# Four fused transformer blocks: 32x64 score tiles, transposed initial states, VectorE sums for the first groups, and heads taken by ScalarE

### What is the reference?

```python
def reference(x, ctx, masks..., weights...):
    # L0: 16-head attention of x over [ctx, x] (128 keys), key mask, then RMSNorm + GELU MLP of width 1024
    attn = softmax(where(mask, q @ k.T / 16, -inf)); x = x + attn @ v @ out_w + out_b; ...
    # L1: RWKV-like layer: five mixed inputs, then a scan over the 64 tokens for each of 32 heads of 8 channels
    out_t = r_t @ (u * k_t v_t + s_t);  s_{t+1} = k_t v_t + w_t * s_t      # s_0 = ctx[:, 2:10], 8 x 8 per head
    # then a group norm, a gate, an output projection and a squared-ReLU channel mix
    # L2: self attention (scores * mask - 10000 * (1 - mask)), cross attention over ctx
    #     with a mask of its own per batch, and a GELU MLP of width 1024
    # L3: attention over layernorm(ctx) with a key mask, added through tanh(gate)
```

### Which lines change?

Five edits, and a new `ORDER` and `BANKS` throughout. First, in self, cross and l3 keys and queries change roles: the keys are copied for even and odd heads (`keo`) and streamed, 128 columns at a time, and the queries of a batch are weights of 32 rows by 64 columns; a score tile has partitions (batch pair member i, 64 queries) and columns (m, r, h, keys). The halves on ACT and DVE are now the keys, the one-instruction copy the queries. Second, the initial states come from HBM as rows `s0T` (8 rows at each 32nd partition) and are transposed into the bank. Third, in the first round L0's exp has no `accum_out`, its drain goes, and DVE sums. Fourth, the heads of self, cross and l3 leave PSUM by ACT (`s_heads`). Fifth, the loads: `s0T` joins ctx and cross masks under one signal `bd_loaded`; the cross masks lose their doubled copy.

```diff
 def scores():                                            # pe_attention
     if masked:
-        for j in range(PT_):
-            pe.matmul(t[j][:, :].rearrange("p (m k) -> p m k", m=CT), ones_bf[32 * j:32 * j + 1, :],
-                      L.mask3[32 * j:32 * j + 1, :].unsqueeze(1).to_broadcast([1, CT, T]), start=True, stop=False)
+        for i in range(TT):
+            for j in range(PT_):
+                pe.matmul(t[j][S * i:S * i + S, :].rearrange("p (n k) -> p n k", n=4), ones_bf[32 * j:32 * j + 1, 0:S],
+                          L.mask3[32 * j:32 * j + 1, P * i:P * i + P].unsqueeze(1).to_broadcast([1, 4, P]), start=True, stop=False)
     for m in range(CT):
-        for b in range(G):
+        for h in range(2):
             for j in range(PT_):
-                q, at = slice(32 * j, 32 * j + 32), m * T + b * S
-                ins = pe.matmul(t[j][:, at:at + S], A.qeo[q, m, b, :, :].rearrange("p r q -> p (r q)"),
-                                A.k[q, m, b * S:(b + 1) * S], start=not masked, stop=not masked or last)
+                for i in range(TT):
+                    q, b = slice(32 * j, 32 * j + 32), 2 * i + h
+                    o = t[j][S * i:S * i + S, m * T:(m + 1) * T].rearrange("p (r h k) -> p r h k", r=2, h=2)[:, :, h, :]
+                    ins = pe.matmul(o, A.q[q, m, b * S:(b + 1) * S], A.keo[q, m, b, :, :], start=not masked, stop=not masked or last)
...
 def spread_values(m, i0):                                # pe_b
...
-        pe.matmul(t[n][:, :].rearrange("p (e b t) -> p e b t", e=2, b=G)[:, :, :, 0], ident[:, :], L.s0[:, m, 2 * i:2 * i + 2, :],
-                  start=True, stop=True).then_inc(bk.full_sem((g, "spread", m, i)), 1)
+        q = slice(32 * i, 32 * i + 2 * G)
+        pe.transpose(t[n][:, :].rearrange("p (e t) -> p e t", t=S)[:, :, 0], L.s0T[q, m, :], ident[q, 32 * i:32 * i + 2 * G]).then_inc(
+            bk.full_sem((g, "spread", m, i)), 1)
...
 def v_attention(v, g, tag, A):
...
-    for c in range(2):
-        for i in range(2):
-            v_heads(v, g, tag, c, i, A.headsT[:, c, i::2, :], VALUE_BIAS[tag])
-        yield
...
 def v_a(v, g):
...
+                    if g < NL:
+                        v.tensor_reduce(L.a_den[:, u % 4, :], L.a_probs[:, u % NP_L0, :].rearrange("p (n k) -> p n k", k=P), AX_X, ALU.add)
+                        v.drain()
                     v.reciprocal(L.a_den[:, u % 4, :], L.a_den[:, u % 4, :]).then_inc(sig["den"].sem, 1)
...
+def s_heads(s, g, tag, A, c):
+    for h in range(2):
+        key = (g, tag, "heads", c, h)
+        s.wait_ge(bk.full_sem(key), bk.full_at(key))
+        src = bk.tile(key)[:, 0:2 * S].rearrange("p (b q) -> p b q", q=S)
+        bias = VALUE_BIAS[tag]
+        s.activation(A.headsT[:, c, h::2, :], src, ACT.Identity, bias=vec(bias, c) if bias else 0.0).then_inc(bk.free_sem(key), 1)
...
 def s_attention(s, g, tag, A):
     for step in range(PT_ + 2):
...
+        if step == PT_:
+            s_heads(s, g, tag, A, 0)
+            yield
...
+    s_heads(s, g, tag, A, 1)
+    yield
...
 def s_a(s, g):
...
-                        s.activation(L.a_probs[:, u % NP_L0, i * P:(i + 1) * P], t[:, i * P:(i + 1) * P], ACT.Exp, bias=L.a_nmax[:, u % 4, i:i + 1],
-                                     accum_out=L.a_den[:, u % 4, i:i + 1])
-                    s.drain().then_inc(bk.free_sem(key), 1)
+                        if g < NL:
+                            ins = s.activation(p, src, ACT.Exp, bias=shift)
+                        else:
+                            ins = s.activation(p, src, ACT.Exp, bias=shift, accum_out=L.a_den[:, u % 4, i:i + 1])
+                    if g >= NL:
+                        ins = s.drain()
+                    ins.then_inc(bk.free_sem(key), 1)
...
 sp.dma_start(L.x, x_d[g].rearrange("(t p) c -> p t c", p=P)).then_inc(sig["x_loaded"].sem, 16)      # sp_lane
+sp.dma_start(L.s0T, a["s0T"][g].rearrange("p (m k) -> p m k", m=CT)).then_inc(sig["bd_loaded"].sem, 16)
```

More of the change, by code:

```diff
@@ L379, in pe_cols, with pe_halves @@
             ins.then_inc(bk.full_sem(key), 1)
-        def pe_queries(pe, g, tag, w, x):
+        def pe_halves(pe, g, tag, what, w, x):
             L = lane(g)
@@ L385, in pe_queries @@
             for m in range(CT):
-                key = (g, tag, "q", m)
+                key = (g, tag, what, m)
                 t = pe_open(pe, key)
@@ L446, in weighted @@
                     pe.wait_ge(bk.free_sem((g, tag, "probsT", j)), bk.taken_at((g, tag, "probsT", j)))
-                keys = [(g, tag, "heads", c, i) for i in range(2)]
+                keys = [(g, tag, "heads", c, h) for h in range(2)]
                 t = [pe_open(pe, key) for key in keys]
-                for bp in range(TT):
+                for i in range(TT):
                     for r in range(2):
@@ L767, in pe_d @@
             pe.wait_ge(bk.free_sem((g, "cross", "normT")), bk.taken_at((g, "cross", "normT")))
-            pe_queries(pe, g, "cross", W["l2_q2"], x)
+            pe_cols(pe, (g, "cross", "q"), W["l2_q2"], x)
             yield
@@ L813, in v_add_rows, with v_half @@
             ins.then_inc(bk.free_sem(key), 1)
[L815 removed]
+        def v_half(v, g, tag, what, out, bias, scale):
             L = lane(g)
             sig = L.sig
[L819 removed]
+            key = (g, tag, what, 1)
             v.wait_ge(bk.full_sem(key), bk.full_at(key))
@@ L1090, in v_d @@
             x = L.x
-            v_keys(v, g, "cross", L.cross, "l2_bk2")
+            v_half(v, g, "cross", "k", L.cross.keo, "l2_bk2", par4)
             yield
@@ L1095, in v_d @@
             yield
-            v_queries(v, g, "cross", L.cross.qeo, "l2_bq2", par4)
+            v_queries(v, g, "cross", L.cross, "l2_bq2")
             yield
@@ L1110, in v_d @@
             yield
-            v_queries(v, g, "l3", L.cross.qeo, None, par4)
+            v_half(v, g, "l3", "k", L.cross.keo, None, par4)
             yield
@@ L1126, in _ @@
             v.drain()
-            for i, (name, par) in enumerate((("l0_bq", par16), ("l2_bq", par4), ("l2_bq2", par4))):
+            for i, (name, par) in enumerate((("l0_bq", par16), ("l2_bk", par4), ("l2_bk2", par4))):
                 v.tensor_scalar(qb[:, i, :], par[:, :], vec(name), None, ALU.mult)
@@ L1158, in s_normT, with s_half @@
             ins.then_inc(bk.free_sem(key), 1)
-        def s_queries(s, g, tag, qeo, bias, scale):
+        def s_half(s, g, tag, what, out, bias, scale):
             L = lane(g)
             sig = L.sig
-            key = (g, tag, "q", 0)
+            key = (g, tag, what, 0)
             s.wait_ge(bk.full_sem(key), bk.full_at(key))
@@ L1324, in s_d @@
             sig = L.sig
+            s_half(s, g, "cross", "k", L.cross.keo, 2, par4)
+            yield
             s_values(s, g, "cross", L.cross)
@@ L1329, in s_d @@
             s_normT(s, g, "cross", lambda ct: L.d_xnT[:, ct, :], "l2_ln2_s", "l2_ln2_b")
-            yield
-            s_queries(s, g, "cross", L.cross.qeo, 2, par4)
             yield
@@ L1343, in s_d @@
             yield
-            key = (g, "l3", "k")
-            s_copy(s, key, flat(L.cross.k), bk.tile(key)[:, :])
+            s_half(s, g, "l3", "k", L.cross.keo, None, par4)
             yield
@@ L1350, in s_d @@
             yield
-            s_queries(s, g, "l3", L.cross.qeo, None, par4)
+            key = (g, "l3", "q")
+            s_copy(s, key, flat(L.cross.q), bk.tile(key)[:, :])
             yield
```

162 lines of the change are left out of this document (80 added, 82 removed).

### What did one profiled run look like?

The page is one execution under the profiler, slowest core; times in us unless marked ns, Lnnn a source line. Parts: engine busy times, 40 slices in busy tenths (PEclk is TensorE's granted clock), DMA queues, the critical chain, the costliest instruction groups (busy, mean ns, idle before and its releaser), DMA issues.

```text
span 1056.1 us, 27681 instructions
## 1 busy us (share of the span) xinstructions
PE 998.5 (95%) x10976; PEld 805.9 (76%) x10976; DVE 717.6 (68%) x1575; ACT 599.9 (57%) x1460; POOL 543.0 (51%) x666
## 2 busy tenths in 40 slices
PE   7768999989999999999999999999999999999997
PEld 4556877667777778888788877767878778888886
DVE  1224236898899879597553536877899888874765
ACT  2469854324444465546887875227555554675672
POOL 0445325664566655467541436636556774664432
PEclk9958999899999999999999999999999999999999
DMA  9601110001000101001020100100010000000001
GB/s 345 249 2 27 26 25 1 2 2 25 2 2 2 33 2 33 2 24 46 12 58 13 37 2 1 48 1 2 1 27 1 2 13 2 13 2 13 13 2 43
DMA packets 28400, 30.47 MB, mean 29 GB/s; under 512 B 16560, under 2 KB 25072, under 8 KB 27632
## 3 DMA queue, kind: packets, MB, share of 16 engines
q1 hardware_dynamic: 27248, 26.85, 7.9%
q10 hardware_dynamic: 1024, 1.85, 0.5%
HBM read 26.59 MB, written 2.10 MB: 27 GB/s over the span
## 4 chain that ended last, share of the span: by engine, by line
PE 70%; DVE 10%; DVEq 5%; issue 5%; ACT 4%; POOL 3%; ACTq 1%; POOLq 1%; DMA 1%
PE bank L504 10%; PE bank L492 10%; PE bank L366 7%; PE bank L378 7%; PE bank L399 7%; PE bank L391 4%; PE bank L435 3%; PE bank L455 3%; PE bank L479 3%; PE bank L533 3%; PE bank L522 3%; DVE lane L1002 2%; DVEq L1005 2%; DVE bank L998 2%; PE bank L659 2%
## 5 line engine op out<-in xcount | busy, mean ns | idle before, releaser
L1403 POOL TENSOR_TENSOR lane<-lane 128x512 f32<-128x512 f32 x160 | 166.6, 1044 | 210.6 <-DVE lane L881 112.0
L1175 ACT COPY lane<-bank 128x512 f32<-128x512 f32 x232 | 131.3, 586 | 158.3 <-PE bank L366 91.7
L366 PE MATMUL bank<-ident,lane 128*128 128x128 f32 x896 | 136.0, 286 | 15.0 <-ACTq L1238 4.5
L366 PEld LDWEIGHTS bank<-ident,lane 128*128 128x128 f32 x896 | 105.8, 146 | 39.1 <-issue 14.9
L1472 POOL TENSOR_TENSOR lane<-lane 128x512 f32<-128x512 f32 x64 | 81.2, 1269 | 67.3 <-DVE lane L1002 66.9
L1236 ACT ACTIVATE lane<-bank,lane 128x128 f32<-128x128 f32 x256 | 90.7, 372 | 22.3 <-DVE lane L931 21.8
L879 DVE TENSOR_REDUCE lane<-lane 128x8 f32<-128x512 f32 x96 | 65.0, 677 | 30.1 <-ACT lane L1194 29.5
L1002 DVE TENSOR_TENSOR_SCAN lane<-lane,bank 128x256 f32<-128x256 f32 x128 | 80.9, 674 | 5.0 <-issue 0.4
L1143 ACT ACTIVATE lane<-lane 128x256 f32<-128x256 f32 x96 | 52.4, 594 | 49.9 <-POOL lane L1388 49.2
L1157 ACT ACTIVATE lane<-bank,vecs 128x256 f32<-128x256 f32 x112 | 55.7, 552 | 42.4 <-PE bank L366 42.1
L1194 ACT ACTIVATE lane<-lane 128x512 f32<-128x512 f32 x96 | 60.3, 634 | 19.7 <-DVE lane L861 19.4
(11 more groups left out here) (159 smaller groups left out, 2298.3 us busy)
## 6 DMA issues: line engine op xcount, KB each, us to landing
lane<-in_inT SPq DMA_DIRECT2D x16, 256.0 KB, 4.7
lane<-in_x SPq DMA_DIRECT2D x16, 256.0 KB, 2.9
w_d<-in_w_d SPq DMA_DIRECT2D x1, 3072.0 KB, 23.1
w_am<-in_w_am SPq DMA_DIRECT2D x1, 2048.0 KB, 14.8
lane<-in_inT SPq DMA_DIRECT2D x16, 128.0 KB, 2.9
lane<-in_ctx SPq DMA_DIRECT2D x8, 256.0 KB, 3.2
out_x<-lane SPq DMA_DIRECT2D x8, 256.0 KB, 2.2
w_c<-in_w_c SPq DMA_DIRECT2D x1, 1792.0 KB, 14.4
```

Of the source, the lines that this page charges most:

```text
L366: ins = pe.transpose(t[:, i * P:(i + 1) * P], src, ident[:, :])
L1175: s.copy(out, src).then_inc(bk.free_sem(key), 1)
L1403: p.tensor_tensor(q, q, den.unsqueeze(2).to_broadcast([P, n, 512 // n]), ALU.mult).then_inc(sig["normal"].sem, 1)
```

### How long did it take before?

| | |
|---|---|
| median of 3 runs | 1057.02 us |
| profiled execution, its own time | 1057.86 us |
| its span, first to last instruction | 1056.1 us |
| mean granted TensorE clock | 0.969 of 2.4 GHz |
| busy: PE / PEld / DVE / ACT / POOL | 95% / 76% / 68% / 57% / 51% |
| chain that ended last | PE 70%, DVE 10%, queues and issue 11%, ACT 4%, POOL 3%, DMA 1% |

### What happened to the run time?

New time over old: 0.984, so faster.

The changed kernel takes 1041.21 us, median of 4 runs (1039.88 to 1042.24), beside 1058.37 us for the kernel before on the same chip (4 runs, 1055.05 to 1061.66). The ratio is 0.984, 95% interval 0.980 to 0.987: 1.6% faster, and 17 us slower than the 1024 us forecast, inside the range of 1004 to 1046. The profiled execution took 1042.24 us, 15.6 less than that of before.

A forecast was written before the change was run, and what follows sets the result against it. It took ACT to bound the start, PE with DVE close behind the scan, PE alone elsewhere. From 1057.9 us, 27.8 carried from PE and 5 at the start gave 1025.1, taken as 1024 for the median; range 1004 to 1046.

The forecast's parts named there:

- A: Rival, score tiles: column strips of one row group take turns, so the scores gain nothing; 1043 us; chance 0.09.
- C: Rival, first round: DVE's sums hold the start, 10 us lost for 5 gained; 1039 us; chance 0.08.
- I let 85% carry, 27.8: Whole kernel: of the 32.7 us by which PE's passes shrink, 85% carries into the time, 27.8 us.
- Score tiles: 24 score calls on PE: 0.92 us each instead of 1.83, saving 21.8 us.
- Initial states: 32 calls on PE: two transposes take 0.12 us in place of 0.46, saving 10.9 us.
- the upper end: Initial states' largest saving, 18.9 us: passes cost 12.2 ns each and the 0.15 us behind the spread's streaming goes too.
- The start: First round's exps: sums on DVE gain 5 us; PE's idle between 40 and 120 us falls to about 13.
- Heads: Heads moved from DVE to ACT: DVE loses 27 us, ACT gains 26 to 36; costed at 0.
- The new order: Written order of steps: its own effect put at 0, with 10 us kept either way.
- B: Rival, score tiles: weight loads wait for their row group's running pass, 2.75 us a call; 1065 us; chance 0.06.
- D: Rival, heads: ACT's queue stops at 48 head pairs for `weighted` and PE waits, 37 us; 1061 us; chance 0.06.
- wrong if PE's idle grows by over 15 us: Sign against the prediction, on PE: idle time growing by over 15 us would show it wrong.

The follow-up runs named there:

- The square: Kernel before, and kernel with only PE's edits in the old order, each with and without DVE's multiplication by k: 1058.96, 1047.04, 1054.72, 1019.46 us.
- run 2: Changed kernel with every score tile computed twice, the second over the first: 1062.27 us.
- run 3: Changed kernel with the first round's sums back in ACT's exp (accum_out and drain): 1049.62 us.
- run 8: Changed kernel with the 96 head instructions back on DVE, each at the place where ACT took it: 1051.57 us.
- Run 5: Changed kernel, same instructions, with another written order and other banks from a search: 1026.49 us.
- run 9: Kernel before with only heads moved to ACT and first groups' sums to DVE, old tiles, old order: 1065.90 us.
- runs 6 and 7: Another written order and banks, for the kernel before: 1063.74 us; and for the kernel before with only the new tiles and transposed initial states: 1059.53 us.
- run 12: Changed kernel with a third written order and banks, from a longer search with irregular delays added: 1043.02 us.

### Why was the prediction half right?

**Direction and mechanism** held: PE's passes shrink by the weight loads' width, and the kernel is faster. That the time lies inside the range is in part luck: its upper end, 1046, was set to hold the rivals A and C, and neither happened. **The step that failed** is "I let 85% carry, 27.8". PE's sum fell by 50.5 us and the span by 16.4, a carry of a third. The prediction had itself written that PE's savings need DVE's relief, and then took the relief as given. But the change hardly relieves DVE: the heads go (27 us by the earlier trace rows), the sums come (21.8, L919), and DVE's busy time stands at 718.9 after 717.6. Only its place moves: 9.8 us out of 180 to 400, 17.1 into 40 to 120. PE and DVE were both near the pace in the scan's stages, and the windows of the earlier trace rows showed it: DVE at 87% and 83%, PE already idle there. The square puts the number on it: PE's edits are worth 3 to 5 us beside the old DVE time and 27.6 beside 44 us less of it.

**Score tiles.** 0.92 us a call was forecast; 1.09 in l3 and 1.14 elsewhere was seen, and the second set of run 2 costs 0.88 to 0.95. So column halves of a row group do run together, and the start of a call costs some 0.2 us more than the rounds. The old price of 1.83 was read from a call of l3; the other 16 took about 1.95. The group has 28.9 us after 47.8, where 24 to 27 were forecast: 18.9 us saved for 21.8. The mask's passes cost 3.4 us for 3.2.

**Initial states.** 5.7 us after 20.4, inside the forecast 3 to 6: 14.7 saved for 10.9. Of what the upper end named, a drain behind the spread, 0.10 us a call is seen in the timeline. What the prediction put at nothing is larger: neighbouring calls of the spread now run side by side, and its busy sum falls by 10.6 us, so that the two sums fell by 25.3 us where 10.9 were forecast and 18.9 was the upper end. The two transposes of a call start together and take 0.11 us, the round of 0.12 that was assumed. The three lines make 44.2 of the 50.5 us.

**The start.** Idle time from 40 to 120 us did not fall to 13, it is 19.5. Still the sums are worth 8 us in the changed kernel (run 3). The granted clock in that stretch is 0.89, where it was 0.79 before and is 0.85 in run 3, whose PE idles 21.6 us there; how the 8 us divide between clock and waits is not shown.

**Heads.** ACT's 596 us and the cost of 27.3 us for L1188 are as forecast (604, 26 to 36). "At 0" was wrong: in the changed kernel the move is worth 10 us (run 8), in which DVE has 23 us more to do.

**The new order** was put at 0, with 10 us either way. Run 5 shows that another order of the same instructions is worth 15 us, so the bound was too narrow.

**Rivals.** A's and C's times, 1043 and 1039, lie nearer to the result than the forecast, and neither happened: a call takes 1.14 us at most and not 1.84, and the sums gain. B is out by the same 1.14. D's waits exist (2.7 us for L1188 here, 4.9 in run 9), at about a tenth of the 37 us. The sentence "wrong if PE's idle grows by over 15 us" came true, with 34.

**What stays open.** Where the change's own 17 us come from: in the old order TensorE's edits gave 3 to 5 us and the two others cost 7, and no run has all edits in the old order. So the new order and what the edits do for one another are not told apart. Why the two edits of run 9 cost 7 us in the old order: 3.3 us of new idle time lie where ACT is at 81%, the place that D named; the rest is not accounted for. Whether the kernel before, or the tiles alone, have a better order: runs 6 and 7 show one other order each, and run 12 shows that such a search can miss. How the 15 us of run 5 divide between the start and the scan was not tried.

### What carries over to other kernels?

Where two engines are both over 80% busy in a stretch, ask of a saving on one what the other has left there, and forecast with that as the limit: here a saving of 40 us and more on PE was worth 3 to 5 us alone, and 28 with DVE relieved. A relief that moves nearly as much work onto the second engine as it takes off leaves that limit standing; what the new place of the work is worth, here 8 us for the sums in one order and nothing seen in another, has to be measured. And where the order of steps is fixed, a new balance wants a new order: try several, for the first may be worth 15 us and the next nothing.

### What did the runs show of the hardware?

- Two column halves of one row group run together: 64 passes in eight tiles of 32x64, following such passes, cost 0.88 us by the timeline and 0.95 by the busy sums (run 2), where a call of four tiles of 32x128 took 1.83 to 1.95.
- Two transposes of 8 rows, each in its own row group, start together and take 0.11 us, as long as one pass with weights of 128 rows and 128 columns that streams 8 columns (0.115).
- Two neighbouring spread calls in different row groups, with their initial states, take 1.39 us where the initial states are 8-row transposes, and 3.11 where they are passes with 128 rows. In the first case passes of the second call start before the transposes of the first.
- PE's busy sum for the same 10944 passes was 948.0, 959.2 and 965.2 us in three orders: a saving read from that sum alone can be off by 17 us. Of the differences, 7.4 and 7.9 us lie in the spread.
